# One kernel on eight cores: the scheduler's order of steps on every engine is replaced by a written list

**Profile.** How to read it: one execution, slowest core, us unless ns; L and a number is a source line. 1 busy time by engine, 2 the same in 40 slices (tenths; PEclk the granted TensorE clock), 3 DMA queues, 4 the chain that set the end, 5 groups by cost and what they waited for, 6 DMA issues and landing times. The chain is left out here.

```text
span 433.3 us, 4242 instructions; the slowest of 8 cores (425.8 to 433.3 us)
## 1 busy us (share of the span) xinstructions
PE 321.8 (74%) x1304; PEld 183.4 (42%) x1304; DVE 298.6 (69%) x446; ACT 231.9 (54%) x382; POOL 206.9 (48%) x310
## 2 busy tenths in 40 slices
PE   1769573696597656096686494499999899989994
...
DVE  1563769999899989999899975967664433343112
ACT  0567579689269678076487566266450233324330
POOL 1001105976564097928488756635742554234330
PEclk9959695799689959679898877889999999999998
...
GB/s 184 347 186 200 188 3 97 0 95 197 2 196 192 98 0 2 0 0 98 97 2 97 98 98 194 95 2 0 0 2 0 2 1 2 0 1 2 2 1 100
DMA packets 6662, 31.12 MB, mean 72 GB/s; under 512 B 876, under 2 KB 1376, under 8 KB 3818
## 3 DMA queue, kind: packets, MB, share of 16 engines
...
HBM read 29.76 MB, written 1.02 MB: 71 GB/s over the span
## 5 line engine op out<-in xcount | busy, mean ns | idle before, releaser
L675 PE MATMUL bank<-bc,pick 96*128 96x250 bf16 x96 | 21.0, 310 | 46.7 <-DVE sbuf L1155 34.4
L706 PE MATMUL bank<-sbuf,ident 128*128 128x500 f32 x96 | 55.3, 708 | 0.0
L1388 POOL TENSOR_TENSOR sbuf<-sbuf 128x500 f32<-128x500 f32 x24 | 33.7, 1428 | 37.6 <-DVE sbuf L1146 24.5
L1388 POOL TENSOR_TENSOR sbuf<-s1buf,sbuf 128x500 f32<-128x500 f32 x24 | 31.0, 1320 | 34.3 <-DVE s1buf L1146 17.5
L1162 DVE TENSOR_TENSOR_SCAN sbuf<-bank,sbuf 128x500 f32<-128x500 f32 x32 | 37.8, 1185 | 0.5 <-DVE tbuf L1211 0.4
L675 PEld LDWEIGHTS bank<-bc,pick 96*128 96x128 bf16 x96 | 7.7, 106 | 69.7 <-DVE sbuf L1155 44.9
L1396 POOL TENSOR_SCALAR rB<-mv 125x2 f32<-125x2 f32 x10 | 3.2, 320 | 61.2 <-DVE mv L1095 60.8
L1155 DVE TENSOR_TENSOR sbuf<-sbuf,bank 128x500 f32<-128x500 f32 x48 | 31.0, 646 | 1.7 <-PE bank L675 1.7
L706 PEld LDWEIGHTS bank<-sbuf,ident 128*128 128x128 f32 x96 | 20.2, 232 | 15.6 <-issue 15.0
L706 PE MATMUL bank<-wout,ident 128*128 128x500 f32 x32 | 19.4, 739 | 7.6 <-DVE wout L1155 7.6
L1162 DVE TENSOR_TENSOR_SCAN sbuf<-wout,sbuf 128x500 f32<-128x500 f32 x16 | 23.8, 1490 | 0.4 <-DVE tbuf L1211 0.2
...
## 6 DMA issues: line engine op xcount, KB each, us to landing
...
```

Of the source, the lines that this page charges most:

```text
L675: last = mm(bank[n][:, k * SEQ:(k + 1) * SEQ], one_hot, bc[b][:, :], start=True, stop=True)
L706: last = mm(bank[YBANK][:, 0:2 * SEQ], ident[:, :], sx_pairs[slot // 2][:, :, k, :], start=i % GROUPS + k == 0, stop=i % GROUPS == GROUPS ...
L1388: G.tensor_tensor(sx[step % SLOTS].rearrange("p (s n) -> p s n", s=2), dtu[b][:, c, :].unsqueeze(1).to_broadcast([P, 2, SEQ]), bb[:, 2 * g ...
```

**Starting point.**

| | before |
|---|---|
| time, median of 3 runs | 435.13 us |
| profiled execution, its own time | 435.49 us |
| span of its slowest core (core 1) | 433.3 us |
| spans of the 8 cores | 425.8 to 433.3 us |
| PE busy | 321.8 us (74%) |
| DVE busy | 298.6 us (69%) |
| ACT busy | 231.9 us (54%) |
| POOL busy | 206.9 us (48%) |

**Task.**

```python
def reference(x, ...):                       # x: (16, 750, 512)
    h = _L0_tok_ref(x)                       # softmax(q.T k / sqrt(ch)) over channels, times v: (16, 250, 512)
    h = h + _L0_attn_ref(_layernorm(h), ...) # selective scan over 250 steps, 16 states for each of 512 channels
    h = h + _L0_ffn_ref(_layernorm(h), ...)  # ternary weights, int8 activations, gate * up, down; hidden 2048
    h = h + _L1_attn_ref(_layernorm(h), ...) # layernorm, QKV, A = sum over time of cos_sim(K)*cos_sim(V), Y = A*Q, W_out
    h = h + _L1_ffn_ref(_layernorm(h), ...)  # W1, quantised gelu, W2; hidden 2048
    return h
```

**Change tried.** The table of steps, the scheduler and its urgencies go. In their place stands `ORDER`, which lists for each engine the steps in which it has a part, in the order of execution. The steps, instructions, buffers and banks are the same. The parts change places within each engine's program. Two steps get a wait of their own that an earlier step in the program gave them before: `spread_c` (C) for the split B and C rows, and `query` (Qt) for the transposed rows and the loaded weights. In the other branch, for weights that are not exact in fp16, the steps of the last block are sorted by stream.

```diff
-NOT_BEFORE = {("WA", 0): 14, ("WP", 3): 17, ("WP", 4): 77, ("WA", 1): 1, ("WA", 2): 35, ("WT", 0): 24,
...
-def step_table(steps):
...
-SIGNAL_US, WINDOW_US = 0.2, 0.3
...
-def plan(steps):
...
-        starts = []
-        for u in can:
-            holders = [freed_by[n] for n in table[u][3] if n in freed_by]
-            if all(h in done for h in holders):
-                starts.append((max([free[u[1]], ready[u]] + [done[h] for h in holders]), u))
-        first, chosen = min(starts, key=lambda s: s[0])
-        start, u = max(((t, v) for t, v in starts if t <= first + WINDOW_US and v[1] == chosen[1]), key=lambda s: way[s[1]])
-        free[u[1]] = start + table[u][0]
-        done[u] = free[u[1]] + SIGNAL_US
-        freed_by.update(table[u][3])
-        can.remove(u)
-        order.append(u)
-        for f in followers[u]:
-            if u in table[f][1]:
...
-    return order
+ORDER = {
...
+    PE: """
...
+        T_s.0.0 T_s.0.1 T_s.0.2 T_v.0 T_s.0.3 T_e.0.0 T_e.0.1 T_e.0.2 T_e.0.3 WM.0 T_h.0.0 T_h.0.1 T_v.1 T_s.1.0 T_s.1.1 F_z.0.0 F_z.0.1 F_p.0 F_b.0 F_d.0.0
+        WM.1 F_d.0.1 T_s.1.2 T_s.1.3 BB.0.0 BB.0.1 T_e.1.0 T_e.1.1 BB.0.2 T_e.1.2 T_e.1.3 C.0.0 BB.0.3 BB.0.4 T_h.1.0 C.0.1 T_h.1.1 C.0.2 SUM.0.0 BB.0.5 C.0.3
...
+        SUM.1.11 C.1.13 C.1.14 SUM.1.12 SUM.1.13 C.1.15 SUM.1.14 SUM.1.15 Y.1.0 Y.1.1 Qp.0.0 Dn.0.0 Qp.0.1 Dn.0.1 A_t.1.0 A_t.1.1 GU.1.0.0 GU.1.0.1 GU.1.0.2
+        GU.1.0.3 GU.1.1.0 GU.1.1.1 X_t.0.0 X_t.0.1 GU.1.1.2 WF KV.0.0 KV.0.1 Qp.1.0 GU.1.1.3 Qt.0.0 Dn.1.0 Qp.1.1 Qt.0.1 A1.0 Dn.1.1 O.0.0 O.0.1 X_t.1.0
+        X_t.1.1 LOOKUP KV.1.0 KV.1.1 X2_t.0.0 X2_t.0.1 Qt.1.0 H.0.0 H.0.1 Qt.1.1 A1.1 H.0.2 H.0.3 O.1.0 O.1.1 Y2.0.0 H.0.4 H.0.5 H.0.6 Y2.0.1 Y2.0.2 H.0.7
+        X2_t.1.0 X2_t.1.1 Y2.0.3 Y2.0.4 H.1.0 H.1.1 H.1.2 H.1.3 Y2.1.0 Y2.1.1 H.1.4 H.1.5 H.1.6 Y2.1.2 Y2.1.3 H.1.7 Y2.1.4 Y2.1.5 Y2.0.5 Y2.1.6 Y2.1.7 Y2.0.6
+        Y2.0.7
+    ACT: """
...
+        E.1.27 E.1.28 E.1.29 WK.3.3 WC.4.0 Qb.0.0 E.1.30 GU.0.1.3 E.1.31 WC.4.1 WK.4.0 WK.4.1 Gl.0.1 Qp.0.0 WC.4.2 Qb.0.1 Qp.0.1 WC.4.3 A_t.1.0 A_t.1.1
+        GU.1.0.0 GU.1.0.1 GU.1.0.2 GU.1.0.3 GU.1.1.0 WK.4.2 WK.4.3 X_t.0.0 X_t.0.1 Gl.1.0 Qb.1.0 KV.0.0 GU.1.1.1 GU.1.1.2 KV.0.1 GU.1.1.3 Qp.1.0 Gl.1.1 Qb.1.1
...
+    DVE: """
...
+        WA.1.1 T_n.1.1 WA.1.3 F_b.0 WM.1 WT.1.0 WT.1.1 WT.1.2 T_s.1.2 T_s.1.3 WT.1.3 T_n.1.2 T_n.1.3 F_e.0 F_f.0 SC.0.0 SC.0.1 SC.0.2 SC.0.3 SC.0.4 SC.0.5
...
+        SC.1.25 SC.1.26 SC.1.27 SC.1.28 GU.0.1.2 SC.1.29 SC.1.30 SC.1.31 SC.1.32 GU.0.1.3 YQ.1.1 Qb.0.0 Y.1.0 Y.1.1 A_la.1 Gl.0.1 Qb.0.1 A_l.1 Dn.0.0 Dn.0.1
+        X1a.0 GU.1.0.0 GU.1.0.1 GU.1.0.2 GU.1.0.3 X1.0 GU.1.1.0 WN WF Gl.1.0 LOOKUP Qb.1.0 KV.0.0 GU.1.1.1 GU.1.1.2 KV.0.1 KP.0.0 GU.1.1.3 Gl.1.1 Qb.1.1
+        KP.0.1 A1.0 Dn.1.0 Qv.0.0 Qv.0.1 Dn.1.1 X1a.1 O.0.0 X1.1 O.0.1 X2a.0 X2.0 KV.1.0 KV.1.1 KP.1.0 X2_t.0.0 X2_t.0.1 KP.1.1 A1.1 Qv.1.0 Qv.1.1 H.0.0 H.0.1
...
+    POOL: """
...
+        WP.4.0.1 WP.4.1.0 WP.4.1.1 Gl.0.0 A_la.1 Gl.0.1 WP.4.2.0 WP.4.2.1 WP.4.3.0 X1a.0 WP.4.3.1 KV.0.0 X1.0 KV.0.1 Gl.1.0 Gl.1.1 LOOKUP X1a.1 X2a.0 KV.1.0
...
+def steps_of(name):
+    return [(kind, *map(int, which)) for kind, *which in (step.split(".") for step in ORDER[name].split())]
+def stream_by_stream(steps):
+    late = {"X2_t": lambda h: -1, "H": lambda f: 2 * f, "Y2": lambda f: 2 * f + 3, "OUT": lambda j: 99}
+    return [s for s in steps if s[0] not in late] + sorted((s for s in steps if s[0] in late), key=lambda s: (s[1], late[s[0]](s[2])))
 
 
 def audio_tower(nc, x, gate_t, up_t, down_t, w1_t, w2_t, w_in, w_out, w_proj, w_dt, cols, b_in, b_out,
@@ -447,17 +281,15 @@
 
         block = ctx.enter_context(nc.Block())
 
-        order = plan(STEPS)
-        cut = order.index((("LOOKUP",), "sync"))
-
         def walk(eng, name, emit, seen):
 
+            order = steps_of(name)
+            cut = order.index(("LOOKUP",))
 
             def run(steps, exact):
                 seen["exact"] = exact
-                for step, engine in steps:
-                    if engine == name and step[0] in emit:
-                        emit[step[0]](*step[1:])
+                for kind, *which in steps:
+                    emit[kind](*which)
 
             run(order[:cut], None)
             eng.wait_ge(flag_done, 1)
@@ -468,7 +300,7 @@
             seen.clear()
             seen.update(before)
             with eng.Else():
-                run(order[cut + 1:], False)
+                run(stream_by_stream(order[cut + 1:]), False)
 
         def taker(eng, seen):
 
@@ -684,6 +516,8 @@
 
             def spread_c(b, i):
 
+                if i == 0:
+                    pe.wait_ge(bc_dve[b], b + 1)
                 if b + i == 0:
                     settled(CBANK)
                 if i > 0:
@@ -783,6 +617,10 @@
                     last.then_inc(kv_ps[b], 1)
 
             def query(b, half):
+                if half == 0:
+                    pe.wait_ge(xt_act[b], KC)
+                    if b == 0:
+                        pe.wait_ge(win_in, 16)
                 n = OWN[b][2 + half]
                 claim(n)
                 for cc in range(2):
```

More of the change, by code:

```diff
@@ L13 @@
 SP, PE, ACT, DVE, POOL = "sync", "tensor", "scalar", "vector", "gpsimd"
-AFTER, BESIDE = "after", "beside"
 OWN = (range(0, 4), range(4, 8))
@@ L19 @@
 ABS_ON = ((ACT, DVE, ACT, DVE),) * 3
-STAGES = {"T": "T_in T_s T_n T_v T_e T_h T_l T_ln",
-          "F": "F_z F_p F_b F_d F_e F_f",
[5 rows of a table removed]
-URGENCY = {"T": (9049, -781), "F": (-657, -5136), "S": (1427, 2195),
-           "A": (-2460, 6440), "X": (-3236, -3126), "H": (-3105, 3156), "W": (3890, -1708, -8138, -4185, 3597)}
-URGENT = {(kind, n): us for stage, kinds in STAGES.items() for kind in kinds.split() for n, us in enumerate(URGENCY[stage])}
-NOT_BEFORE = {("WA", 0): 14, ("WP", 3): 17, ("WP", 4): 77, ("WA", 1): 1, ("WA", 2): 35, ("WT", 0): 24,
-              ("WT", 2): 107, ("WC", 4): 62, ("T_in", 1): 13, ("A_l", 0): 13, ("GU", 0): 28, ("KV", 0): 30, ("H", 0): 43}
@@ L36, in step_table @@
-def step_table(steps):
[L39 to L135, removed]
-                (DVE, 1.5, only_if(b == 0, ("TAB",))), (ACT, 1.2), (POOL, 6, BESIDE, (DVE, ("KV", b, j)), only_if(j, ("KP", b, 0))),
-                banks={banks_of_b[k]: (("KV", b, j), DVE), banks_of_b[k + 1]: (("KV", b, j), DVE)})
-            add(("KP", b, j), (DVE, 0.8, ("KV", b, j)))
[L139 to L142, removed]
-        add(("A1", b), (DVE, 2.5, ("KP", b, 0), ("KP", b, 1)), (PE, 0.7), banks={banks_of_b[0]: (("Qv", b, 0), DVE)})
-        for j in range(2):
-            add(("O", b, j), (PE, 3.43, ("Qv", b, 0), ("Qv", b, 1), only_if(b == 0, ("WO",))), (DVE, 1.4, (POOL, ("X1", b))),
-                banks={banks_of_b[j]: (("O", b, j), DVE)})
-        add(("X2a", b), (DVE, 0.5, ("O", b, 0), ("O", b, 1)), (POOL, 2.5))
-        add(("X2", b), (DVE, 1.2, ("X2a", b), ("O", b, 0), ("O", b, 1), ("LOOKUP",)))
-        for h in range(2):
-            add(("X2_t", b, h), (PE, 0.5, ("X2", b)), (ACT, 0.5), (DVE, 0.6), banks={banks_of_b[h]: (("X2_t", b, h), DVE)})
-        for g in range(8):
-            add(("H", b, g), (SP, 0, only_if(g, (PE, ("H", b, g - 1))), ("LOOKUP",)), (PE, 1.72, ("X2_t", b, 0), ("X2_t", b, 1)),
-                (ACT, 1.1, only_if(g > 1, (POOL, ("H", b, g - 2)))), (DVE, 0.35, only_if(g > 1, (PE, ("Y2", b, g - 2)))), (POOL, 1.15),
-                banks={banks_of_b[2 + g % 2]: (("H", b, g), ACT)})
-            add(("Y2", b, g), (SP, 0, only_if(g, (PE, ("Y2", b, g - 1))), ("LOOKUP",)), (PE, 1.72, ("H", b, g)),
-                banks=None if g else {banks_of_b[0]: (("OUT", b, 0), DVE), banks_of_b[1]: (("OUT", b, 1), DVE)})
-        for j in range(2):
-            add(("OUT", b, j), (DVE, 0.7, ("Y2", b, 7)), (SP, 0))
-    last_in_slot = {}
-    load_before = ("T_in", 0)
-    for m in range(5):
-        for i in range(4):
-            s = i if m < 3 else i % 2
-            add(("WL", m, i), (SP, 3.3, (AFTER, load_before), last_in_slot.get(s)))
-            load_before = ("WL", m, i)
-            last_in_slot[s] = ("WT", m, i) if m < 3 else ("WK", m, i)
-    round_before = None
-    for m in range(3):
-        for i in range(4):
-            add(("WA", m, i), (ABS_ON[m][i], 1.95 if ABS_ON[m][i] == ACT else 2.3, ("WL", m, i)))
-            add(("WT", m, i), (DVE, 1.25, ("WM", m)), (ACT, 2.1))
-            if round_before:
-                for e in (DVE, ACT):
-                    units[("WT", m, i), e][2].append((round_before, e))
-            round_before = ("WT", m, i)
-        add(("WM", m), (PE, 0.15, *[("WA", m, i) for i in range(4)]), (DVE, 0.6), banks={2: (("WM", m), DVE)})
-    for m in (3, 4):
-        for i in range(4):
-            add(("WC", m, i), (ACT, 1.85, ("WL", m, i), ("WT", 2, 3)))
-            for h in range(2):
-                add(("WP", m, i, h), (POOL, 2.5, ("WC", m, i)))
-            add(("WK", m, i), (ACT, 1.95, ("WP", m, i, 0), ("WP", m, i, 1)))
-    add(("WN",), (DVE, 0.1, ("WK", 4, 3)))
```

(10 more changed lines are left out.)

64 lines of the change are left out of this document (35 added, 29 removed), and 5 rows, old and new, of the table STAGES.

**Outcome.** Change in run time: -5.7%.

The kernel with the written list takes 410.5 us (median of 4 runs, 409.38 to 411.22), against 435.19 us for the kernel before with one more run of it counted in. The ratio is 0.9432 (95% interval 0.941 to 0.9454), so the change takes 24.7 us off. The prediction was 427.0 us with a range of 420 to 433.5: the direction was right, the gain three times as large as forecast and outside the range.

The account below looks back on a forecast made before the run. DVE was taken to bound the kernel until stream 1's ternary block, PE from A_t.1 on. The terms were 435.1 - 11.0 + 3 + 1 - 1 = 427.1 us; predicted 427.0 us, range 420 to 433.5.

Parts of the forecast that it names:

- The end is set by DVE first, by PE from the transposes A_t.1 on, and the work behind is the same.: Whole kernel: DVE limits until stream 1's ternary block; from A_t.1 at 279.75 us PE is full, with equal work behind.
- Taking the quantised product Qb.0.0, the last gate step and the down projection from before the end of the scan brings its output 4.9 + 1.9 + 4.2 = 11.0 us forward.: End of stream 1's scan: stream 0's steps on DVE and PE move behind it, bringing its output 11.0 us forward.
- I give 3 us back for what now stands ahead of A_l.1.: Behind stream 1's scan: Qb.0.0 ahead of Y.1.0, Gl.0.1 and Qb.0.1 ahead of A_l.1, estimated to cost 3 us.
- Earlier stages may give another microsecond.: Stages before the end of stream 1's scan: may take another microsecond off.
- The dense part costs one more.: Dense part behind A_t.1: PE waits for X1.0 and once near X2_t.1, 1 us more than its gaps cost before.
- A_t.1 then starts about 8 us earlier: Start of stream 1's transposes on PE: about 8 us earlier than 279.75 us, near 272 us.

**Why the gain was three times the forecast.**

The main cause of the 24.7 us lies on DVE, which bounds the kernel until stream 1's ternary block begins. Half of the gain is duration: DVE's TENSOR_SCALARs in the two int8 quantisations ahead of the ternary blocks (A_l.0 of stream 0, A_l.1 of stream 1) ran beside large TENSOR_TENSORs of POOL before, and mostly don't any more. A_l.0 went from 12.5 to 6.3 us and A_l.1 from 10.6 to 4.6 without any change in their instructions. The other half is order: 11.6 us between A_l.0 and the output of stream 1's scan, much of it because steps of stream 0 no longer stand inside the end of that scan, and 3 us from the front (the steps up to A_l.0), less 4 us that came back as waits.

The part of A_l.0 is shown by putting it back. With one pair of POOL's weight steps and a broadcast moved so that POOL worked beside A_l.0 again, and DVE's program untouched, A_l.0 took 11.8 to 13.0 us on six of eight cores and the kernel 419.2 us instead of 409.5 (ratios to the old kernel 0.9578 and 0.9347). The stretches of DVE's program behind A_l.0 kept their length up to the scan's output.

Point by point:

- "The end is set by DVE first, by PE from the transposes A_t.1 on, and the work behind is the same." Right. The dense part is as full as before, and PE's last instruction came 22.4 us earlier in the median core, nearly what had been gained by the first gate product of stream 1 (22.8).
- "Taking the quantised product Qb.0.0, the last gate step and the down projection from before the end of the scan brings its output 4.9 + 1.9 + 4.2 = 11.0 us forward." The direction and the mechanism hold, and the size is too large for these moves. The output came 11.6 us closer to A_l.0 (13.2 on the traced cores), but not by them alone. Made alone in the old order, these moves shortened the second half of the scan by 9.1 us; undone in the new order, they lengthened it by 5.0. The rest came from the middle of the list, so that the total lies near 11 is partly luck. Undoing them cost the kernel 8 us (417.6 against 409.5), about half of it because A_l.1, behind the scan, then met POOL again and took 8.2 to 10.2 us. In that kernel Qb.0.0 took 1.29 us in its old place, not 4.93: 3.6 of the 4.9 us were overlap with POOL, which the forecast took for the size of the step.
- "I give 3 us back for what now stands ahead of A_l.1." 4.0 were given back, partly elsewhere: A_l.1 started 1.5 us later behind the scan's output, and 2.5 us went ahead of the first gate product, where ACT had waited 4.98 us for a transfer of weights and PE 3.08 for ACT.
- "Earlier stages may give another microsecond." It was 3.0 where before and after were first compared. With only the front written the kernel gained 10.4 us on a chip where the old front ran later. The old front's length goes with TensorE's granted clock: within one execution its two cores at a mean of 0.74 and 0.75 of full speed reached A_l.0 at 175.6 and 175.2 us, its six at 0.83 to 0.85 at 166.5 to 171.9. The new front took 168.2 to 171.2 us at 0.78 to 0.87. The front put back into the new list cost 14.4 us, but that carries 6.1 us of waits that come from the joint.
- "The dense part costs one more." Hardly to be seen: 0.4 us by the medians.
- The failed step is "A_t.1 then starts about 8 us earlier": it started 26.6 us earlier on the traced cores, and the step behind it that went wrong is that the sum took every step's duration from the rows of before as a property of that step and only moved steps about. There was no term for A_l.0 at all, and A_l.1, whose row of 4.69 us for a pair was on the table, stood in it unchanged. That left out 12.2 us. The smaller misses are 2.2 us of the scan's output and 1.9 of the front.

It could have been read from the trace of before. The same operation on the same shape had several durations there: in A_l.0 a pair of TENSOR_SCALARs of 125x512 took 2.81 us, the next 4.57, and the third 0.75. The TENSOR_REDUCE between them took 1.27, the same as everywhere. Where a duration varies at equal shape, something else sets it, and the long rows all lay beside TENSOR_TENSORs of POOL (4.86, 4.38 and 6.66 us of them without a gap), each ending 0.28 us behind one of them.

The Trainium skill has the rule for this on the page "SBUF — State Buffer", section "Who interferes with whom": VectorE instructions that can run in a two-port mode, tensor_scalar among them, and those with two inputs in SBUF share a pair of ports with GpSimd, whoever comes first holds it for its whole instruction and the other blocks; "Issue order, not op shape, decides who blocks." The trace agrees on the blocking: 0.75 to 1.0 us for a pair of TENSOR_SCALARs with POOL idle or in small operations, 1.84 to 4.69 with POOL in large TENSOR_TENSORs, and a TENSOR_REDUCE that never changes. On who comes first, starts less than 0.1 us apart don't tell here: at 171.99 us DVE's record begins 0.08 us ahead of POOL's at 172.07, and DVE was the one stretched. The old list scheduler had one duration for each kind of step and no such coupling between two engines, as the prediction had none.

A shorter duration is not a gain by itself. With Qb.0.0 alone moved in the old order to where POOL was idle, it took 1.29 us instead of 4.93 and the kernel stayed the same (ratio 0.999), since PE's down projection, ahead of the scan's last sum, waited for it.

The parts don't add. In the old order the front alone gave 10.4 us and the end of the scan alone 4.4, together 14.8; the new order gives 29.2 on the chips of the experiments. Part of the missing 14 is the overlap at A_l.0, 7 to 10 us when it is put back. Another part is the weights' chain: with the end of the scan alone as written, Qb.0.0 still met a large operation of POOL (4.91 us) and PE stood 5.07 us for ACT, which waited for POOL. The middle of the list, which brings those weight steps forward, was not run by itself. A_l.1's 6 us were not isolated either: its duration changed with the end of the scan (4.5 us with it as written, 8.2 to 10.2 with it put back), together with the rest of that stretch. And why the overlap beside A_l.0 costs 9.7 us by the medians, when A_l.0 grew by 5.5, is open; the one traced execution cost 7.2.
